# Routing ahead of a mixture-of-experts stage: other group sizes, the root at set tiles, choices and weights one step earlier

## The diff under test

The groups become 2, 4, 8, 12 and 9 tiles. The root of the next group is taken ahead of a set tile (0, 4, 11, 20) instead of four tiles before the group's end. `choose` for both experts runs in one step, three steps after the group's last tile; `place` and `weigh` come in the step after, with `weights` and `places`; `numbers`, the norm and the copies move one step forward too.

```diff
--- before.py
+++ after.py
@@ -48,7 +48,8 @@
 VW = HD + 1
 MASK = -1.0e9
 ZR = 7
-GROUPS = ((0, 2), (2, 9), (9, 17), (17, 26), (26, 35))
+GROUPS = ((0, 2), (2, 6), (6, 14), (14, 26), (26, 35))
+ROOT_AT = (0, 4, 11, 20)
 RING = 26
 CAP = ROWS + R
 SPARE = MT - 2 * ROWS // R
@@ -930,7 +931,7 @@
                 if 0 <= k - 3:
                     c_route(k - 3)
                 for n, (lo, hi) in enumerate(GROUPS[:-1]):
-                    if k == hi + 5:
+                    if k == hi + 4:
                         places(n)
             places(len(GROUPS) - 1)
             pe.wait_ge(g_acc, len(GROUPS))
@@ -1227,18 +1228,18 @@
                 if 0 <= k - 1 < NT:
                     c_square(k - 1)
                 for n, (lo, hi) in enumerate(GROUPS[:-1]):
+                    if k == hi + 4:
+                        weights(n)
                     if k == hi + 5:
-                        weights(n)
-                    if k == hi + 6:
                         numbers(n)
                     for i in range(lo, hi):
-                        if k == hi + 5 + (i - lo) // 2:
+                        if k == hi + 4 + (i - lo) // 2:
                             c_copy(i)
             weights(len(GROUPS) - 1)
             numbers(len(GROUPS) - 1)
             for n, (lo, hi) in enumerate(GROUPS):
                 for i in range(lo, hi):
-                    if n == len(GROUPS) - 1 or hi + 5 + (i - lo) // 2 >= NT + 2:
+                    if n == len(GROUPS) - 1 or hi + 4 + (i - lo) // 2 >= NT + 2:
                         c_copy(i)
 
 
@@ -1392,7 +1393,7 @@
                 pool.wait_ge(g_meta, n + 1)
                 pool.wait_ge(g_idx, n + 1)
                 for i in range(lo, hi):
-                    if i == max(lo, hi - 4) and n + 1 < len(GROUPS):
+                    if n + 1 < len(GROUPS) and i == ROOT_AT[n]:
                         scale(n + 1)
                     pool.wait_ge(c_img, i + 1)
                     for k in range(2):
@@ -1751,15 +1752,13 @@
                 for n, (lo, hi) in enumerate(GROUPS[:-1]):
                     if k == hi + 3:
                         choose(n, 0)
+                        choose(n, 1)
                     if k == hi + 4:
-                        choose(n, 1)
-                    if k == hi + 5:
+                        place(n)
                         weigh(n)
-                    if k == hi + 6:
-                        place(n)
                         total(n)
                     for i in range(lo, hi):
-                        if k == hi + 4 + (i - lo) // 2:
+                        if k == hi + 3 + (i - lo) // 2:
                             c_norm(i)
             last = len(GROUPS) - 1
             choose(last, 0)
@@ -1768,7 +1767,7 @@
             weigh(last)
             for n, (lo, hi) in enumerate(GROUPS):
                 for i in range(lo, hi):
-                    if n == last or hi + 4 + (i - lo) // 2 >= NT + 2:
+                    if n == last or hi + 3 + (i - lo) // 2 >= NT + 2:
                         c_norm(i)
             total(last)
 
```

## The computation

```python
h = tokens(x); h = concat(h, txt)                 # 64 samples x 69 tokens x 256
h = h + window_attention(layernorm(h))
u = layernorm(h)
u = u + attention(rms_norm(u, norm1_w))           # part of the ffn
n = rms_norm(u, norm2_w)
logits = n @ router_w + router_b                  # 8 experts
topv, topi = top_k(logits, 2)
topw = softmax(topv)
out = h + u + sum_k topw[k] * expert[topi[k]](n)  # W3 @ ((W2 n + b2) * silu(W1 n + b1)) + b3
```

## Where the time went without the edit

| | |
|---|---|
| median of three runs | 1714.28 us (1709.62 to 1715.45) |
| the profiled execution's own time | 1713.92 us |
| its span, first to last instruction | 1711.8 us |
| PE busy | 1446.0 us (84%) |
| VectorE (DVE) busy | 1239.3 us (72%) |
| ScalarE (ACT) busy | 936.4 us (55%) |
| GpSimd (POOL) busy | 480.0 us (28%) |
| PE, expert stage's first product, L959 | 28% of the chain that ended last |
| POOL, transfers to `xs_d`, L1399 | 3% of that chain |

### Profiler output for the unedited kernel

One profiled execution on the slowest core, in us unless ns is written; L12 is line 12 of the kernel. 1 busy time (PEld: TensorE's weight loads), 2 busy tenths in 40 slices (PEclk: granted clock), 3 DMA queues, 4 the chain that ended last, 5 costly groups with the idle time before them and its releaser, 6 DMA issues.

```text
span 1711.8 us, 34271 instructions
## 1 busy us (share of the span) xinstructions
PE 1446.0 (84%) x10076; PEld 1263.0 (74%) x10076; DVE 1239.3 (72%) x2506; ACT 936.4 (55%) x2505; POOL 480.0 (28%) x628
## 2 busy tenths in 40 slices
PE   6778766674499999997870799999999999999997
PEld 4445433332288888885760799999999999999997
DVE  0479999999655665564673688888888888888885
ACT  1223323222165555653550677777777777777774
POOL 1135555554300000000377032322223232232322
PEclk9899876665599999998995899999999999999998
DMA  5577865566111111111455677777776767777672
GB/s 156 122 204 173 203 132 122 127 135 148 31 25 29 29 27 30 27 27 27 142 183 180 215 194 241 197 229 211 206 238 191 233 203 216 226 192 242 195 228 53
DMA packets 172707, 256.33 MB, mean 150 GB/s; under 512 B 26462, under 2 KB 124652, under 8 KB 172524
## 3 DMA queue, kind: packets, MB, share of 16 engines
q1 hardware_dynamic: 157196, 235.41, 46.5%
q0 software_dynamic: 15456, 20.27, 7.4%
HBM read 202.57 MB, written 53.06 MB: 149 GB/s over the span
## 4 chain that ended last, share of the span: by engine, by line
PE 63%; DVE 17%; POOL 6%; issue 5%; ACT 4%; DMA 3%; SPq 1%; POOLq 0%; DVEq 0%; ACTq 0%
PE bank L959 28%; PE bank L984 14%; DVE mem L1506 4%; PE bank L772 3%; DVE mem L1508 3%; DVE mem L1485 3%; DVE sc L1487 3%; POOL xs_d L1399 3%; PE bank L792 2%; PE bank L780 2%; PE bank L739 2%; PE bank L646 2%; ACT mem L1124 1%; PE bank L770 1%; PE bank L951 1%
## 5 line engine op out<-in xcount | busy, mean ns | idle before, releaser
L959 PE MATMUL bank<-xmh,w12h 128*128 128x256 f32 x1344 | 382.0, 284 | 1.4 <-DVE xml L1797 1.4
L959 PE MATMUL bank<-xmh,w12l 128*128 128x256 f32 x1344 | 381.9, 284 | 0.0
L959 PE MATMUL bank<-xml,w12h 128*128 128x256 f32 x1344 | 381.8, 284 | 0.0
L1422 POOL DMA_INDIRECT out_rows<-mem,idm x84 | 140.5, 1673 | 448.3 <-ACT mem L1281 403.8
L959 PEld LDWEIGHTS bank<-xmh,w12h 128*128 128x128 f32 x1344 | 259.2, 193 | 1.8 <-DVE xml L1797 1.8
L959 PEld LDWEIGHTS bank<-xml,w12h 128*128 128x128 f32 x1344 | 259.2, 193 | 0.0
L959 PEld LDWEIGHTS bank<-xmh,w12l 128*128 128x128 f32 x1344 | 259.1, 193 | 0.0
L1816 DVE SCALAR_TENSOR_TENSOR mem<-bank,mem 128x256 f32<-128x256 f32 x336 | 161.4, 481 | 129.0 <-ACT mem L1252 129.0
L1252 ACT ACTIVATE mem<-bank,mem 128x256 f32<-128x256 f32 x336 | 158.8, 473 | 172.4 <-PE bank L959 156.0
L1797 DVE TENSOR_TENSOR w12l<-w,w12h 128x512 fp32r<-128x512 f32 x336 | 218.2, 692 | 24.5 <-ACT w12h L1269 24.5
L1269 ACT CAST w12h<-w 128x512 fp32r<-128x512 f32 x336 | 191.6, 623 | 28.7 <-DMA w<-in_w 28.7
(11 more groups left out here) (182 smaller groups left out, 2920.1 us busy)
## 6 DMA issues: line engine op xcount, KB each, us to landing
w<-in_w SPq DMA_DIRECT2D x84, 1024.0 KB, 6.9
w3s<-in_w SPq DMA_DIRECT2D x42, 1024.0 KB, 5.5
mem<-qkv_d SPq DMA_DIRECT2D x34, 768.0 KB, 8.9
qkv_d<-mem SPq DMA_DIRECT2D x70, 192.0 KB, 2.7
mem<-xs_d SPq DMA_DIRECT2D x42, 258.0 KB, 3.2
mem<-in_xp SPq DMA_DIRECT2D x19, 384.0 KB
mem<-in_b SPq DMA_DIRECT2D x42, 128.0 KB, 5.2
us_d<-mem SPq DMA_DIRECT2D x35, 128.0 KB, 2.4
```

Source lines behind the costliest of these rows:

```text
L959: last = pe.matmul(ps, w[c], x[c], start=(q == 0), stop=(q == len(parts) - 1))
L1422: nc.gpsimd.indirect_dma_start(out=out_f[:, :], out_offset=bass.IndirectOffsetOnAxis(ap=idm[s][m][:], axis=0), in_=ym[s][:, m], in_offset= ...
```

## On the chip

The kernel needs nearly the same time, 0.49% more.

The changed kernel takes 1721.16 us (median of 16 runs, 1717.03 to 1728.54) against 1712.92 us (16 runs) for the kernel before: ratio 1.0049, 95% interval 1.0034 to 1.0063. It is slower by 8.2 us.

The account below looks back on a forecast made before the run. The prediction took GpSimd's transfers, last held up by the fourth group's place numbers, to bound the expert stage's start. Numbers near 887.6 plus 42 transfers put the last issue 2.3 us later: 1714.3 + 2.3, about 1716.6 us, range 1710 to 1723.

Parts of the forecast that it names:

- the first group would start about 3 us sooner and the second some 6: GpSimd's first two groups: no wait for squares of nine tiles; tile 5 known instead of tile 8; neither reaches the end.
- 42 transfers: GpSimd after the fourth group's place numbers: 41 x 1.264 us plus 2.3 for one root, last issue at about 942.0.
- the sum: Whole kernel: 1714.3 + 2.3, about 1716.6 us, from a last issue 2.3 us later, nothing else changing.
- The likeliest case: Whole kernel time within 0.3% of the kernel before, chance 0.62.
- 887.6: Time at which the fourth group's place numbers would be ready; before they were ready at 890.40.
- 54.1 us: From the fourth group's place numbers to the last issue: 41 transfers of 1.264 us plus 2.3 for one root.
- the readiness of the fourth group's numbers: Router loop: step begins near 876, twelve-wide choices and one step less need 11 to 12 us, ready near 887.6.
- near 876: Start of the fourth group's choosing step, before at 877.79; sooner through 14 tiles chosen before, not 17, and fewer root waits.
- the 6 and 4 that the forecast's figures give: GpSimd's later dry spells: eight tiles come in about 18 us against 12 of work, twelve in about 27 against 23.
- the way from the numbers to the last issue: GpSimd's transfers after the fourth group's numbers: 41 x 1.264 us plus 2.3 for one root, ending at about 942.0.
- The strongest way to a slower end: Root at tile 11 waits for tile 25's square, fourth choice behind it; places near 893, time 1722 us; slower: chance 0.25.

## Review

### Why the prediction was right in its mechanism and too small in its size

The main cause of the loss is the group sizes: with groups of 4, 8 and 12 tiles GpSimd, whose transfers set when the expert stage can start, runs dry three times (5.62, 8.85 and 5.63 us) instead of once (8.12 us), and the last time 21 tiles are still to be sent. With the new groups and the loop's old steps the kernel took 1.0041 times as long as before; with the new steps and the old groups 1.0015; with both 1.0049. With the group of 12 cut into two of 6 the last dry spell vanished and the ratio fell to 1.0021, although tile 25 was then numbered 4.5 us later than in the change.

Point by point:

- The prediction said that the first group would start about 3 us sooner and the second some 6, and that this would not reach the end, because GpSimd would run dry again later. Right: counted from the loop's first add, they came 2.5 and 5.1 us sooner and the last issue 8.0 us later.
- It said that the end is set by when the row numbers of tiles 14 to 25 are ready, plus 42 transfers. Right: those transfers follow without another dry spell, and cutting that group moved the end.
- It gave the sum as +2.3 us, "no change". The likeliest case failed: the loss is 8.2 us, though the range, 1710 to 1723, holds it. The last issue was forecast 126.9 us after the loop's first add and came at 132.6, and two terms make up these 5.7 us. (The terms as the prediction wrote them, 887.6 and 54.1 us, add up to 0.3 us less than its 942.0.)
- The larger is the readiness of the fourth group's numbers, forecast at 72.5 us and measured at 75.9. What fails is the start of the loop step in which VectorE chooses for that group, "near 876", which is 60.9 us after the first add: it began at 65.3. The sum took the move of both choices into one step as free for the steps ahead. With the new groups and the old steps the step did begin at 60.5 us and the numbers came at 72.4, as forecast, and GpSimd's later dry spells were 6.01 and 4.95 us, near the 6 and 4 that the forecast's figures give; in the change they were 8.85 and 5.63. In the three profiles with both choices in one step and a fourth group that ends at tile 25 that step began at 65.2 to 65.6 us, in the three with two steps at 60.5 to 62.7. What follows is shorter, 10.5 us instead of 12.6, so that one step less to wait gives back part of the delay and, in the old groups, all but 0.3 us of it (numbers at 75.6 against 75.3). These are single executions, and the one with the new groups and the old steps was the shortest of its 12; the times, 1.0041 and 1.0049, do not tell the two kernels apart.
- The combined step shows on TensorE, which counts places only after the second choice: it stood 1.83, 1.75, 3.85 and 2.75 us there in the change, against 0.80, 0.89, 1.10 and 1.30 with the same groups and two steps. But up to the fourth choice's step TensorE was idle only 0.9 us longer in all; the other 3.9 us of the delay were longer busy time, at a granted clock of 0.90 instead of 1.00. In the four profiles with the combined step that clock was 0.90 to 0.93, in the three without it 0.95 to 1.00. That the standstills bring the clock down is not shown. Fewer tiles hardly shorten a choice: VectorE took 2.9 us for both choices of 2 tiles and 4.1 us for those of 12.
- The smaller term is the way from the numbers to the last issue, forecast at 54.4 us and measured at 56.8: 1.0 us until the first transfer of the group, and one transfer of 2.46 us instead of 0.96. The forecast counted neither, and the kernel before has such a transfer too (2.47 us).
- The strongest way to a slower end, 1722 us, was said to be that the root taken at tile 11 would wait for the square of tile 25, and the fourth choice behind it. In the change it did not: that root began right behind the transfer before it. The slower end came another way, so that 1721 us lies inside the range is partly luck.

The stores of results, for which VectorE waits up to 1.97 us at a time in the change, look like the cause in the trace but are not shown to be: with four buffers for the results no such wait is left, the fourth group's numbers still come at 75.7 us, and a wait for a load (2.17 us) and one for a late square (3.84 us) stand in their place. How much of the slower loop is due to these transfers, to TensorE's standstills and to its clock stays open.

### What to carry to other kernels

A serial engine that feeds the next stage ends at its last dry spell plus all that is then left to do; here a gain ahead of that was lost. So size the groups such that each one keeps that engine busy until the next is ready (4 tiles at 2.53 us each do not cover the arrival of 8 at 1.7 us or more), and keep a late group from being much larger than the one ahead of it (12 after 8 left GpSimd dry, 6 and 6 did not). Work that moved one step sooner in a loop that several engines share came with longer standstills and later steps here, so count in time on the engine that waits, not in steps.

### What the runs showed of the hardware

The granted clock of TensorE fell after some standstills. The windows of the change around the 3.85 us standstill (us, busy time and count, granted clock, DMA share, GB/s):

```profile
851.50:857.00 5.50, 5.38 (x38) 1.00 0.67 196
860.90:865.90 5.00, 4.92 (x28) 0.66 0.22 58
866.60:872.00 5.40, 4.94 (x34) 1.00 0.48 141
```

Ahead of it the engine was busy at 1.00, the 2.4 GHz level; after it the mean was 0.66, so part of the stretch ran at the 1.2 GHz level, and four projection matmuls took 1.50 us instead of 1.03. The Trainium skill, page "TensorE: Matmul & The Clock Gate", Part 1, says that the default state is throttled and activity releases it; this trace agrees, 0.66 after a standstill and 1.00 again when work went on. The kernel before shows the same after its own third choice, 0.52 from 862.30 to 865.20 behind a standstill of 1.11 us, so the dip is not new with the change. With the new groups and the old steps the clock stayed at 1.00 behind one of 1.10 us (852.50 to 857.50), so the length of a standstill alone did not decide it.

The power operation of the reciprocal root on GpSimd took longer for more tiles, though far less than in proportion: 0.71 us for 2 tiles, 1.04 for 4, 1.67 for 8, 1.83 for 9 and 2.30 for 12.
